# Second MLP product with high parts first, moved table loads, and three transfers issued by GpSimd

### What is the reference?

```python
# layer 0 (LayerNorm, exact gelu)
x = x + gate_msa * attention(layernorm(x) * (1 + scale_msa) + shift_msa)
x = x + gate_mlp * (gelu(modulated(layernorm(x)) @ fc1_w + fc1_b) @ fc2_w + fc2_b)
# layer 1 (RMS norm; q and k are RMS-normalized per head; tanh gates; tanh gelu)
q, k = rmsnorm(q), rmsnorm(k)
attn = softmax(q * 18 ** -0.5 @ k.T)          # per head
x = x + tanh(gate_msa) * ((attn @ v) @ proj_w.T + proj_b)
x = x + tanh(gate_mlp) * (gelu(modulated(rmsnorm(x)) @ fc1_w.T + fc1_b) @ fc2_w.T + fc2_b)
```

### What does the change do?

- The 27 matmuls of a half of the second MLP product (`fc2`) went by block, three ways each (high x high, high x low, low x high). Now 18 with the high activation `g_hi` come first, waiting for `ghi_done`, then nine with the low part `g_lo`.
- GpSimd issues the second half of the q side (three transfers) of each layer-1 unit's stacked rows; SyncE keeps 21. They count on semaphores of their own, `rows_in`.
- ScalarE loads the table of the exponential ahead of the first `qk_high`, and in steps with a unit R loads the gelu table after piece 3 of the loop instead of before the loop.
- Three pieces are reordered: `exps(S, 3)` before `qk_high(X, 2)` on ScalarE, `gated(O, 1)` before `normalize(R, 0)` and `qk_low(X, 2)` after it on VectorE, `project(O, 1)` before `heads_transpose(X, 2)` on TensorE.

```diff
         stack_in, nm_in, v_in = ([sem(f"{s}{p}") for p in range(2)] for s in ("stack_in", "nm_in", "v_in"))
         v_out, stored = sem("v_out"), sem("stored")
+        rows_in = [sem("rows_in0"), sem("rows_in1")]
         bn_done, aggr_done, var_done, rstd_done = (sem(s) for s in ("bn_done", "aggr_done", "var_done", "rstd_done"))
...
             if layer_of(u) == 0:
                 return stack_in[0], 16 * STACK_DMAS * (u + 1)
-            return stack_in[u % 2], 16 * STACK_DMAS * ((u - NB) // 2 + 1 + (NB if u % 2 == 0 else 0))
+            return stack_in[u % 2], 16 * (21 * ((u - NB) // 2 + 1) + (STACK_DMAS * NB if u % 2 == 0 else 0))
+
+        def q_rows(u):
+
+            return rows_in[u % 2], 48 * ((u - NB) // 2 + 1)
...
                     sp.wait_ge(sc_ps, n_chunks(u - 1))
                 sp.wait_ge(qkh_done, 3 * u + 1 + side)
-                for half in range(2):
+                for half in ((0,) if side == 0 and layer_of(u) == 1 else (0, 1)):
                     for part, tile in enumerate((qk_h, qk_h, qk_l) if side == 0 else (qk_h, qk_l, qk_h)):
...
                 pool.tensor_tensor(rstd[:, k, :], vtmp[:, k, :], neg_half[:, :], ALU.pow).then_inc(rstd_done, 1)
+            def stack_rows_q(u):
+
+                if u == NB:
+                    pool.wait_ge(ordq_done, 2 * u)
+                    pool.wait_ge(ordk_done, 2 * u)
+                else:
+                    pool.wait_ge(sc_ps, n_chunks(u - 1))
+                pool.wait_ge(qkh_done, 3 * u + 1)
+                for part, tile in enumerate((qk_h, qk_h, qk_l)):
+                    if tile is qk_l:
+                        pool.wait_ge(qkl_done, 3 * u + 1)
+                    to = stack[64 + DH * part:64 + DH * part + DH, u % 2, 0, 0:7 * TOK].rearrange("d (h t) -> d h t", h=7)
+                    pool.dma_start(to.bitcast(F32), tile[0:BLK, TOK:2 * TOK].bitcast(F32)).then_inc(rows_in[u % 2], 16)
+
             def h_lo(u, phase):
...
                 if is_unit(G):
                     g_low(G, 2)
+                if is_unit(X) and layer_of(X) == 1:
+                    stack_rows_q(X)
                 if is_unit(R):
...
                 if part == 0 and u > 0:
                     act.wait_ge(*stacked(u - 1))
+                    if layer_of(u - 1) == 1:
+                        act.wait_ge(*q_rows(u - 1))
                 rows, cols = (BLK, 2 * TOK) if part < 2 else (4 * DH, TOK)
...
                 first = is_unit(S) and layer_of(S) == 0
                 second = is_unit(S) and layer_of(S) == 1
+                if is_unit(S):
+                    act.preload_act_table_set(EXP_SET)
                 if late_heads:
                     qk_high(X, 0)
-                if is_unit(S):
-                    act.preload_act_table_set(EXP_SET)
                 if is_unit(O):
...
                 if is_unit(S):
                     exps(S, 2)
+                    exps(S, 3)
                 if late_heads:
                     qk_high(X, 2)
-                if is_unit(S):
-                    exps(S, 3)
                 if second:
...
                 if n == 0:
                     load_w1(0)
-                if is_unit(O):
-                    act.preload_act_table_set(GELU_SETS[layer_of(O)])
                 if second:
                     o_copy(S, 3)
+                if is_unit(O) and not is_unit(R):
+                    act.preload_act_table_set(GELU_SETS[layer_of(O)])
                 front = n_front(R)
...
                     if n == 1 and i == 4:
                         w2_high(0)
+                    if i == 3 and is_unit(O) and is_unit(R):
+                        act.preload_act_table_set(GELU_SETS[layer_of(O)])
                     if i == turn:
...
                 if is_unit(O):
                     gated(O, 0)
+                    gated(O, 1)
+                if is_unit(R):
+                    normalize(R, 0)
                 if late_heads:
                     qk_low(X, 2)
-                if is_unit(R):
-                    normalize(R, 0)
                 if is_unit(O):
-                    gated(O, 1)
                     stats(O, 1)
...
                     if layer_of(u) == 1:
                         pe.wait_ge(*stacked(u))
+                        pe.wait_ge(*q_rows(u))
                         if u < NB + 2:
...
                     pe.matmul(ps[:, (W0, W1)[t], 0:D], ones_r[:, :], b2[:, layer_of(u), :], start=True, stop=False)
                 for n in range(7 * part, min(7 * part + 7, 27)):
-                    m, way = n // 3, n % 3
-                    if t == 0 and n % 9 == 0:
-                        pe.wait_ge(glo_done, 3 * u + n // 9 + 1)
+                    m, way = (n // 2, n % 2) if n < 18 else (n - 18, 2)
+                    if t == 0 and n < 18 and n % 6 == 0:
+                        pe.wait_ge(ghi_done, 3 * u + n // 6 + 1)
+                    elif t == 0 and n >= 18 and n % 3 == 0:
+                        pe.wait_ge(glo_done, 3 * u + n // 3 - 5)
                     g, w = ((g_hi, 0), (g_hi, 1), (g_lo, 0))[way]
...
                     scores(S, 2)
                     scores(S, 3)
+                if is_unit(O) and second:
+                    project(O, 1)
                 if late_heads:
                     heads_transpose(X, 2)
-                if is_unit(O) and second:
-                    project(O, 1)
                 if n == 0:
```

### What did one profiled run look like?

One profiled execution on the slowest core, in us unless ns is written; L12 is line 12 of the kernel. 1 busy time (PEld: TensorE's weight loads), 2 busy tenths in 40 slices (PEclk: granted clock), 3 DMA queues, 4 the chain that ended last, 5 costly groups with the idle time before them and its releaser, 6 DMA issues.

```text
span 746.3 us, 14703 instructions
## 1 busy us (share of the span) xinstructions
PE 652.6 (87%) x5630; PEld 573.5 (77%) x5630; DVE 435.9 (58%) x854; ACT 406.9 (55%) x703; POOL 289.6 (39%) x299
## 2 busy tenths in 40 slices
PE   8798869799999997887889887898888898889977
PEld 6776759799998886777769777696776777768866
DVE  4553654557585738656669575684766758445240
ACT  3235466456575757363575675756466474546622
POOL 4201246325252426152442566424244332424433
PEclk8967679999999999999999999999999999989999
DMA  7555647454454574123033540313214031220100
GB/s 215 123 104 148 157 118 153 82 131 87 126 98 116 118 159 88 44 78 88 11 89 90 177 145 13 102 51 85 75 35 110 18 93 53 66 79 10 40 25 17
DMA packets 110611, 67.46 MB, mean 90 GB/s; under 512 B 41307, under 2 KB 108701, under 8 KB 110542
## 3 DMA queue, kind: packets, MB, share of 16 engines
q1 hardware_dynamic: 105334, 61.88, 34.0%
q10 hardware_dynamic: 5208, 4.65, 2.4%
HBM read 30.27 MB, written 7.11 MB: 50 GB/s over the span
## 4 chain that ended last, share of the span: by engine, by line
SPq 30%; PE 23%; DVE 14%; POOL 11%; ACT 8%; DMA 7%; issue 7%; POOLq 0%; ACTq 0%; DVEq 0%
SPq L355 16%; SPq L339 12%; PE ps L1316 7%; PE ps L1539 3%; PE ps L1521 3%; POOL g_lo L490 3%; DVE mx L1044 2%; POOL qk_row L498 2%; DVE rs L1030 2%; PE ps L1431 2%; DMA stack<-qk_h 2%; DMA xr<-in_x 2%; POOL hs L475 2%; PE ps L1228 2%; DMA v_scratch<-qk_row 1%
## 5 line engine op out<-in xcount | busy, mean ns | idle before, releaser
L490 POOL TENSOR_TENSOR g_lo<-g_y,g_hi 128x768 fp32r<-128x768 f32 x48 | 87.7, 1836 | 186.4 <-ACT g_hi L726 186.4
L1521 PE MATMUL ps<-hs,w 128*128 128x256 f32 (+1 forms) x1008 | 137.0, 291 | 7.3 <-ACT g_y L721 4.2
L1521 PEld LDWEIGHTS ps<-hs,w 128*128 128x128 f32 (+1 forms) x1008 | 127.0, 193 | 14.1 <-ACT g_y L721 7.2
L1539 PE MATMUL ps<-w,g_hi 128*128 128x288 f32 x576 | 122.3, 302 | 16.5 <-POOL g_lo L490 16.5
L702 ACT ACTIVATE prob<-ps 128x1024 f32<-128x1024 f32 x96 | 95.2, 1024 | 31.9 <-PE ps L1465 17.5
L1539 PEld LDWEIGHTS ps<-w,g_hi 128*128 128x128 f32 x576 | 94.1, 191 | 20.1 <-POOL g_lo L490 18.7
L721 ACT ACTIVATE g_y<-ps 128x256 f32<-128x256 f32 x144 | 54.6, 383 | 74.2 <-PE ps L1521 69.0
L1539 PE MATMUL ps<-w,g_lo 128*128 128x288 f32 x288 | 88.5, 307 | 0.0
L1044 DVE TENSOR_REDUCE mx<-ps 128x4 f32<-128x1024 f32 x64 | 75.4, 1221 | 20.9 <-PE ps L1431 20.8
L1316 PE MATMUL ps<-wqkv,hs 128*128 128x288 f32 (+1 forms) x448 | 75.0, 320 | 5.3 <-POOL wqkv L506 4.8
L1316 PEld LDWEIGHTS ps<-wqkv,hs 128*128 128x128 f32 (+1 forms) x448 | 66.7, 205 | 9.3 <-issue 5.0
(11 more groups left out here) (139 smaller groups left out, 1139.0 us busy)
## 6 DMA issues: line engine op xcount, KB each, us to landing
stack<-qk_h SPq DMA_DIRECT2D x124, 126.0 KB
stack<-qk_l SPq DMA_DIRECT2D x62, 126.0 KB
w_raw<-in_w SPq DMA_DIRECT2D x6, 432.0 KB, 5.1
xp<-in_x SPq DMA_DIRECT2D x16, 144.0 KB, 4.0
v_scratch<-qk_row SPq DMA_DIRECT2D x16, 144.0 KB, 3.2
v_sb<-v_scratch SPq DMA_DIRECT2D x8, 288.0 KB, 5.5
xr<-in_x SPq DMA_DIRECT2D x8, 288.0 KB, 3.0
gate_a<-gates_scratch SPq DMA_DIRECT2D x16, 144.0 KB, 3.7
```

The lines of the kernel that those rows point to most:

```text
L490: pool.tensor_tensor(g_lo[:, 3 * j:3 * j + 3, :], g_y[:, (u + j) % 2, :, :], g_hi[:, 3 * j:3 * j + 3, :].bitcast(F32), ALU.subtract).then_ ...
L1521: ins = pe.matmul(ps[:, (W0, W1)[m % 2], 0:TOK], w1[0:rows, b, m * P:(m + 1) * P], hs[0:rows, 1, a, :], start=(n == 0), stop=(n == len(PAS ...
L1539: ins = pe.matmul(ps[:, (W0, W1)[t], 0:D], g[:, m, t * P:(t + 1) * P], w2[:, w, m, :], start=False, stop=(n == 26))
```

### How long did it take before?

| | |
|---|---|
| median of 3 runs | 754.58 us (751.24 to 757.15) |
| profiled execution: time, span | 748.62 us, 746.3 us |
| PE / PEld busy | 652.6 us (87%) / 573.5 us (77%) |
| DVE / ACT / POOL busy | 435.9 us (58%) / 406.9 us (55%) / 289.6 us (39%) |
| chain that ended last: SPq, PE, DVE, POOL, ACT, DMA | 30%, 23%, 14%, 11%, 8%, 7% |

### What happened to the run time?

Run time went down by 4.5%.

The changed kernel takes 721.55 us (median of 4 runs, 716.27 to 723.16) against 754.6 us before; the ratio is 0.9552, with a 95% interval of 0.9488 to 0.9617. The profiled execution took 720.11 us with a span of 718.2 us, 28.1 us less than the 746.3 us before.

The account below looks back on a forecast made before the run. It took each second-layer step as a ring through SyncE's transfers and TensorE's work, 44.74 us. Gains of 28 us there, 2 in the first layer and 1 in the tail gave 754.6 - 31 = 724 us, range 711 to 740.

Parts of the forecast that it names:

- Its main reason: Second-layer step: a closed loop from transposed heads through SyncE's 24 transfers back to the transposes, 44.74 us; two waits cost 4.0 us.
- The wait for low parts: Second-layer step, before the transposes: fourteen second-product matmuls run on high parts first, so this wait, 2.1 us a step, goes.
- The scaled heads were ready in time: Second-layer step, before the transposes: scaled heads were ready about when the fourteen matmuls on high parts would end.
- SyncE was to lose 2.5 us a step: Second-layer stacked rows: three issues of about 0.8 us leave SyncE, more than TensorE's 1.58 us wait; 1.9 us counted.
- The table load: Second-layer step: 1.28 us leaves ScalarE's path to projection and exponentials, letting TensorE keep pace; adds nothing of its own.
- Eight steps at 3.5 us, 28 us: Second layer: of 2.1 + 1.9 = 4.0 us a step, 3.5 counted over eight steps, 28 us.
- The first layer was to give 2 us: First layer, TensorE busy 34.54 of 35.63 us: moved table load gives 0.3 us in six steps, 2 us.
- the tail 1: End of the kernel, where the last unit waits for low parts: a gain of 1 us.
- The danger: Second layer: GpSimd issues of 4 us overrun its 5.84 us gap, eight steps lose 48; near 773 us; slower 0.07.

### Why was the prediction right, and where its steps missed?

The prediction was 724 us with a range of 711 to 740; 721.55 us was measured. Its main reason held; several of its terms were off, and part of the agreement is luck.

**The main cause, shown by undoing its parts.** A step of the second layer is a ring: head transposes on TensorE, splitting, the issues of the stacked rows on SyncE, the last landing, maxima and the rest of TensorE's work, and the next transposes. The change took 4.4 us off a step of 44.74 us, at two places: 2.44 us from the landing to SyncE's first issue, since TensorE no longer waits there for the low parts of the activation, and 1.94 us from SyncE's first issue to its last, since SyncE issues 21 transfers instead of 24. The seven periods between the landings of the first and the last layer-1 unit went from 318.94 to 291.11 us, and the rest of the span changed by less than 1 us: the measured gain is the ring's. Of the 27.8 us, 17.9 lie on the way from landing to first issue and 9.9 in SyncE's windows (from first issue to last). With only the old order of the second product put back, the kernel took 739.56 us, 18.0 more; with only the three transfers put back on SyncE, it took 743.56 us, 22.0 more; with both put back and only the new places of the table loads and pairs kept, it took 759.2 us, 37.7 more, nearly the sum. Both are needed. A lower granted clock (0.92 over the span instead of 0.94) is part of the first two losses, so they are more than the parts are worth on the ring: about 17 us for the order and 10 us for the transfers over seven periods.

**The wait for low parts was to go, 2.1 us a step: right.** With the old order put back, the wait of 2.14 us ahead of the transposes returned and the full-clock steps took 42.7 to 43.1 us instead of 40.3 to 41.1. The scaled heads were ready in time, as forecast: in the step read GpSimd ended them 0.14 us before the transposes began.

**SyncE was to lose 2.5 us a step, of which 1.58 to 1.9 us could be cashed, the wait for the landing: too large, and wrong in the picture.** SyncE's window shrank by 1.94 us in the step read, and by 1.4 us in the mean of the seven periods (18.5 to 17.1 us), not by 2.5. In the step read one of its other issues took 1.66 us instead of 0.78, just after GpSimd had issued. And the wait for the rows was not what was cashed: it stayed at 14.5 us (15.6 before), since taking time off the front of the ring made TensorE arrive earlier as well. With the transfers back on SyncE it grew to 28.7 us, which shows that SyncE's issues were the longer path. On issuing from several engines, the Trainium skill, page "Perfetto Trace Analysis", section "DMA Optimizations", says that balancing transfers across the engines that can issue them may help where generating descriptors is the bottleneck. The trace agrees: before the change SyncE issued almost without a gap for 18.62 us of a step in which the DMA engines were busy for a share of 0.24, and the three issues moved to GpSimd took 10.3 us out of SyncE's seven windows.

**The table load was to let TensorE keep pace and add nothing of its own: right in the sum, not in the mechanism.** With the table loads and the reordered pairs back in their old places, the step took 40.78 us instead of 40.37. But SyncE, which with three issues fewer is done sooner with the rows of q, then stood for 1.1 to 1.2 us in every unit ahead of the rows of k, since the table load delayed their high parts. So beside the moved transfers the load's old place does lie on the ring. It did not show in the time, because single issues on SyncE that are slow in the changed kernel were not slow there: the windows add up to 119.6 and 119.4 us. That they cancel is luck. Alone, without the other two parts, the new places changed no step at an equal clock, and the kernel took 759.2 us against 753.81: there they only lengthen a wait. With the old places the kernel took 5.7 us more, and in the profile all of it lies in the head and the tail, at lower granted clocks; its cause stays open.

**Eight steps at 3.5 us, 28 us: right total, two errors that cancel, which is luck.** Only seven periods lie between the eight landings, and they gave 27.8 us, 4.0 us each; the eighth occurrence lies ahead of the first landing, in a stretch that gained 0.5 us in all. Single periods at a full clock gained 4.1 to 4.4 us; two neighbouring ones, in which the second layer's weights for the second product are loaded and split, gained 6.5 us together (92.94 to 86.43 us).

**The first layer was to give 2 us and the tail 1: both missed.** They gave nothing. Up to the first landing of stacked rows the gain is 0.5 us (344.71 to 344.17), and after the last the kernel is 0.3 us slower (82.65 to 82.92). In the head TensorE stood idle for 7.4 us less (43.3 us before, 35.8 after) and was busy for 6.9 us more for the same matmuls, at a mean granted clock of 0.90 instead of 0.92. In the tail the last unit's second product had lost only some 0.2 us to its low parts before the change (two of its matmuls that start 0.13 us apart elsewhere stand 0.37 us apart there), so there was nothing to win.

**The danger, issues on GpSimd of 4 us each and an end near 773 us, did not come.** They took 0.65 to 0.91 us each, in time in which GpSimd had stood idle. (By its own terms that way gives 754.6 + 48 - 28 = 774.6 us.)

### What carries over to other kernels?

When a pipeline's step closes on itself, find the ring by following one thing round until it comes back, and count only what lies on it; a change to it shows in the distance between two passages of the same point. A wait is the difference of two paths: it can stay as long as it was while both get shorter, as here, or shrink while the kernel gets slower, as with the old table places (3.6 us against 14.5), so the change of a wait is not the gain. Where an engine does nothing but issue transfers for 18 of 45 us, a few issues given to an engine that is idle at that moment can be worth more than half of their time: here 1.4 us a step of the 2.5 us that they had held SyncE. Taking them away can also bring the next wait forward: with the table load in its old place SyncE then stood for 1.1 to 1.2 us a step.

### What was not expected of the hardware?

- Issuing on GpSimd kept it busy for about as long as SyncE: 0.65 to 0.91 us for a 126 KB transfer between on-chip buffers, 0.78 us (median) on SyncE. The median from issue to landing was 3.7 us (`qk_h`) and 4.9 us (`qk_l`) beside SyncE's stream. The Trainium skill, page "DMA: Bandwidth & Descriptors", section "Anatomy of one DMA — SWDGE (gpsimd) path", fits 2.0 us plus the bytes at 436 GB/s for a transfer issued by GpSimd, by which 126 KB would be an estimated 2.3 us; the trace shows more, and nothing waited for it.
- In the changed kernel single issues on SyncE took up to 1.95 us instead of 0.78; in the step shown two that take 1.60 us together elsewhere took 2.48:

```profile
580.10 2.48 SPq L344 DMA_DIRECT2D stack<-qk_h  x2
```

  In each unit of the changed kernel one or two of SyncE's sixth to eighth issues, about when GpSimd issues or just after, were slow by 0.2 to 1.2 us; in the kernels with all 24 on SyncE none of the first nine was slow by more than about 0.1 us, though later ones reached 1.52 us. With the old places of the table loads, where SyncE stands for 1.1 to 1.2 us while GpSimd issues, those issues were slow by 0.16 us at most. So these slow issues stand only in kernels in which GpSimd issues as well; what holds an issue up was not tried and is open.
- The granted clock differs between kernels that do the same matmuls. Over the seven periods it was 1.00 and 0.99 in the two kernels in which TensorE waited least for rows and low parts (3.6 and 14.5 us over the span), 0.96 to 0.97 in the three with 27.8 to 32.1 us, and 0.94 in the one with 40.8 us. With all issues on SyncE a period at 0.96 took 1.2 to 1.5 us more than its two neighbours at 1.00 (43.49 us against 42.04 and 42.33). So a loss of clock came on top of a longer wait in these traces, one for each kernel; that the wait is its cause is not shown.
